# A Mamba-style mixer, MoE FFN and attention on one core: order of the sum-of-squares matmul and of the residual, and the place of the FFN weight load

**Profiler page.** The page is one execution under the profiler, slowest core; times in us unless marked ns, Lnnn a source line. Parts: engine busy times, 40 slices in busy tenths (PEclk is TensorE's granted clock), DMA queues, the critical chain, the costliest instruction groups (busy, mean ns, idle before and its releaser), DMA issues. The chain is left out here.

```text
span 2746.5 us, 42314 instructions
## 1 busy us (share of the span) xinstructions
PE 2537.2 (92%) x14144; PEld 1770.3 (64%) x14144; DVE 1924.8 (70%) x3759; ACT 1452.7 (53%) x3497; POOL 392.4 (14%) x448
## 2 busy tenths in 40 slices
PE   3579999999999999999999999996989889999799
PEld 2467777777776777776777677764874534444488
DVE  5367878777787787787877887865556467676354
ACT  2265656556657566566666565643223346666311
POOL 2101111111111111110110110122220011111121
PEclk7799999999999999999999999998999989999899
DMA  2322232223223223223323223212013111110000
GB/s 91 97 59 65 66 90 67 62 69 89 64 61 97 63 68 90 59 71 88 67 65 88 67 64 84 68 26 88 0 74 124 66 47 41 36 40 25 1 12 19
DMA packets 195003, 172.68 MB, mean 63 GB/s; under 512 B 31264, under 2 KB 157296, under 8 KB 193136
## 3 DMA queue, kind: packets, MB, share of 16 engines
q1 hardware_dynamic: 189344, 168.13, 22.3%
q10 hardware_dynamic: 5456, 2.00, 0.3%
HBM read 151.70 MB, written 18.38 MB: 62 GB/s over the span
## 5 line engine op out<-in xcount | busy, mean ns | idle before, releaser
L487 PE MATMUL bank<-xh,wh 128*128 128x512 f32 x1152 | 467.4, 406 | 49.4 <-DVE wl L838 33.6
L694 ACT ACTIVATE xch<-bank,pk 128x64 f32<-128x64 f32 x1024 | 219.9, 360 | 530.0 <-PE bank L569 528.9
L617 PE MATMUL bank<-wo,yt 128*128 128x512 f32 x1024 | 452.1, 594 | 16.7 <-issue 13.8
L487 PE MATMUL bank<-xl,wh 128*128 128x512 f32 x1152 | 452.3, 393 | 0.0
L487 PE MATMUL bank<-xh,wl 128*128 128x512 f32 x1152 | 452.2, 393 | 0.0
L812 DVE SCALAR_TENSOR_TENSOR cacc<-raw,cwh,cacc 128x512 f32<-128x512 f32 x480 | 360.5, 751 | 44.4 <-ACT cacc L796 32.9
L617 PEld LDWEIGHTS bank<-wo,yt 128*128 128x128 f32 x1024 | 192.9, 190 | 238.1 <-issue 235.3
L487 PEld LDWEIGHTS bank<-xh,wh 128*128 128x128 f32 x1152 | 218.4, 190 | 97.6 <-DVE wl L838 34.4
L487 PEld LDWEIGHTS bank<-xh,wl 128*128 128x128 f32 x1152 | 218.1, 189 | 47.7
L487 PEld LDWEIGHTS bank<-xl,wh 128*128 128x128 f32 x1152 | 218.7, 190 | 40.3
L2043 ACT ACTIVATE at_PT<-bank 128x512 f32<-128x512 f32 (+3 forms) x384 | 167.4, 498 | 118.3 <-PE bank L1958 113.8
(11 more groups left out here) (246 smaller groups left out, 4637.6 us busy)
## 6 DMA issues: line engine op xcount, KB each, us to landing
xn<-w_hs_dram SPq DMA_DIRECT2D x112, 256.0 KB, 2.7
EC<-ecum_scratch SPq DMA_DIRECT2D x112, 256.0 KB, 8.6
xn<-w_gate_dram SPq DMA_DIRECT2D x80, 256.0 KB, 3.0
wo<-w_out_dram SPq DMA_DIRECT2D x8, 2048.0 KB, 9.1
rawx<-w_gate_dram SPq DMA_DIRECT2D x48, 256.0 KB, 3.1
rawx<-w_hs_dram SPq DMA_DIRECT2D x48, 256.0 KB, 2.7
qk_scratch<-at_part SPq DMA_DIRECT2D x48, 256.0 KB
at_qT<-qk_scratch SPq DMA_DIRECT2D x32, 192.0 KB, 2.6
```

The source lines that it names most:

```text
L487: mm = nc.tensor.matmul(BA[bank][:, :], w[:, s, k, :], x[:, k, tok], start=(k == 0 and m == 0), stop=(k == KC - 1 and m == 2))
L617: mm = nc.tensor.matmul(BA[b][:, :], yt[:, j * P:(j + 1) * P], wo[:, j, :], start=(j == 0), stop=(j == JT - 1))
L694: o = nc.scalar.activation(xch[:, hh * HP:(hh + 1) * HP], BT[1 - u][:, i * HP:(i + 1) * HP], ACT.Copy, scale=pk[:, h, c, O_DT + hh:O_DT + ...
```

**Starting point.**

- median of 3 runs: 2751.07 us (2749.75 to 2751.44)
- profiled execution: 2748.32 us, span 2746.5 us
- TensorE, VectorE, ScalarE, GpSimd busy: 92%, 70%, 53%, 14% of the span
- mean granted TensorE clock: 0.967
- TensorE idle between 200 and 1720 us, all releasers: 12.1 us before L617 (issue, 7 times), 3.4 us before L525 (ScalarE em L711, 7 times)
- last sum-of-squares matmuls of the mixer: 1863.50 and 1879.22 us
- last multiplication by EC of the mixer (L886): 1865.11 us
- load of wgu, of wd (3584 and 1792 KB), issue to landing: 11.4 us, 15.2 us

**Computes.**

```python
def mixer(x, ...):                      # _L0_attn_a_ref
    proj = einsum('bsd,ed->bse', x, in_proj_w)          # gate, hBC, dt
    hBC = silu(conv1d(hBC, conv_w) + conv_b)            # hs, B, C
    ...                                                 # chunked scan: Y_diag + Y_off + hs * D
    g = y * silu(gate)
    gg = g.reshape(b, s, G, INTER // G)                 # G = 8 groups
    var = mean(gg * gg, axis=-1, keepdims=True)
    gg = gg * rsqrt(var + EPS)
    out = gg.reshape(b, s, INTER) * norm_w
    return einsum('bsi,oi->bso', out, out_proj_w)

def ffn(hid, ...):                      # 16 experts, top 2, all computed and weighted
    logits = x @ gate_w.T
    ...
    h = silu(x @ g.T) * (x @ u.T)
    return einsum('bei,hei,be->bh', h, d_r, w)

x = x + mixer(layernorm(x))
x = x + ffn(layernorm(x))
x = x + attention(layernorm(x))
x = x + ffn(layernorm(x))
```

**Patch.** Three things. The sum-of-squares matmul is issued behind the output projection in every slot, where it was ahead of the last convolution tile in the slots that have such tiles. The residual of the slot before is added behind y on VectorE, ahead of it before. The FFN weight tiles get the addresses of xh, xl, rawx, wh and wl, which are free after the mixer's last projection tile, and SyncE requests them in slot 6 of the last group, behind the request for the last decay; the block that requested them is gone. In the FFN the wait for `rev` moves from the start of VectorE's program to the first use of it.

```diff
+        with ExitStack() as ahead:
+            wgu = sb(ahead, "wgu", [P, KC, 2, F])
+            wd = sb(ahead, "wd", [P, FT, C])
+            wr = sb(ahead, "wr", [P, KC, E])
+        FW = (wgu, wd, wr, s_w, s_wd)
...
-        with nc.Block() as block:
-            @block.sync
-            def _(sp):
-                sp.dma_start(wr[:, :, :], A["gate_w"]).then_inc(s_w, 16)
-                sp.dma_start(wgu[:, :, :, :], A["w_gu"]).then_inc(s_w, 16)
-                sp.dma_start(wd[:, :, :], A["w_down"]).then_inc(s_wd, 16)
+        sb(top, "wgu_kept", [P, KC, 2, F])
+        sb(top, "wd_kept", [P, FT, C])
+        sb(top, "wr_kept", [P, KC, E])
...
@@ mixer: mask is allocated behind wl now
@@ pe_slot
             for r in range(len(mine)):
-                if r == len(mine) - 1:
-                    pe_squares(pe, g, z, last)
                 tile(r)
...
             mm.then_inc(pe_out.sem, 1)
-            if not mine:
-                pe_squares(pe, g, z, last)
+            pe_squares(pe, g, z, last)
@@ dv_slot
             if not last:
                 dv_small(dve, *nxt)
-            if z > 0:
-                dv_residual(dve, g, z - 1, OUT_BANK[z - 1])
             pe_out.wait(dve, n)
...
                 o.then_inc(dv_yd.sem, 1)
+            if z > 0:
+                dv_residual(dve, g, z - 1, OUT_BANK[z - 1])
@@ slot_loads
                     step, mine = tiles_of(g, z)
+                    if end and z == NT - 2:
+                        wgu, wd, wr, s_w, s_wd = FW
+                        pe_P.wait(sp, LAST_TILE)
+                        sp.dma_start(wr[:, :, :], A["gate_w"]).then_inc(s_w, 16)
+                        sp.dma_start(wgu[:, :, :, :], A["w_gu"]).then_inc(s_w, 16)
+                        sp.dma_start(wd[:, :, :], A["w_down"]).then_inc(s_wd, 16)
@@ ffn, VectorE
-                dve.wait_ge(s_rev, 1 if first_use else 2)
-
...
                     V = nc.vector
+                    if isinstance(z, int) and z == 0:
+                        dve.wait_ge(s_rev, 1 if first_use else 2)
```

More of the change, by code:

```diff
@@ L108, in build @@
         turned = sem(top, "turned")
[L111 to L115, removed]
         s_w, s_wd = sem(top, "d_ffn"), sem(top, "d_ffn_down")
-        with nc.Block() as block:
-            @block.sync
-            def _(sp):
-                sp.dma_start(wr[:, :, :], A["gate_w"]).then_inc(s_w, 16)
-                sp.dma_start(wgu[:, :, :, :], A["w_gu"]).then_inc(s_w, 16)
-                sp.dma_start(wd[:, :, :], A["w_down"]).then_inc(s_wd, 16)
+        with ExitStack() as ahead:
[3 more added lines that the diff above has]
+        FW = (wgu, wd, wr, s_w, s_wd)
+        mixer(nc, A, FW, xr, ident, identb, nhalf, stat, mv, rstd, xn, BANK, pack_dram, rows_dram, ecum_dram, skip_dram, sb, sig, sem, turned, debug)
+        sb(top, "wgu_kept", [P, KC, 2, F])
+        sb(top, "wd_kept", [P, FT, C])
+        sb(top, "wr_kept", [P, KC, E])
         SG = {}
-        FW = (wgu, wd, wr, s_w, s_wd)
         ffn(nc, A, FW, SG, xr, ident, nhalf, stat, mv, rstd, xn, BANK, sb, sig, sem, "f1")
@@ L145, in _, with mixer @@
                 sp.wait_ge(s, 16)
-def mixer(nc, A, xr, ident, identb, nhalf, stat, mv, rstd, xn, BANK, pack_dram, rows_dram, ecum_dram, skip_dram, sb, sig, sem, turned, debug):
+def mixer(nc, A, FW, xr, ident, identb, nhalf, stat, mv, rstd, xn, BANK, pack_dram, rows_dram, ecum_dram, skip_dram, sb, sig, sem, turned, debug):
     with ExitStack() as ctx:
@@ L159, in mixer @@
         xl = sb(ctx, "xl", [P, KC, T], F32R)
-        mask = sb(ctx, "mask", [P, P])
         rawx = sb(ctx, "rawx", [P, KC, P])
@@ L163, in mixer @@
         wl = sb(ctx, "wl", [P, WR, KC, P], F32R)
+        mask = sb(ctx, "mask", [P, P])
         wo = sb(ctx, "wo", [P, JT, C])
```

**Forecast.** TensorE was taken to bound the mixer, a ScalarE-cast, VectorE-subtract chain the step into the FFN. Load -10.8, second FFN -1, squares -2, residual +1.5 summed to -12.3 us: 2738.5 us, range 2731 to 2743.

**Effect.** Change in run time: -0.21%.

| | before | changed |
|---|---|---|
| median | 2750.71 us of 11 runs (2747.59 to 2754.42) | 2744.95 us of 11 runs (2742.95 to 2748.89) |
| ratio | | 0.9979, 95% interval 0.9970 to 0.9988 |
| profiled execution: time, span | 2748.32, 2746.5 us | 2743.82, 2741.9 us |
| TensorE, VectorE, ScalarE, GpSimd busy | 92%, 70%, 53%, 14% | 93%, 71%, 53%, 14% |

The change makes the kernel 0.2% faster, 5.8 us, about half of what was forecast; the time lies just above the forecast range. First the boundary between mixer and FFN, in the timeline of the changed kernel (start, duration, engine, line, operation; in brackets the idle time before and its releaser). It answers to the earlier trace rows.

What follows compares the result with a forecast made beforehand.

Steps and rivals of the forecast that it cites:

- the first gate matmul starts 10.8 us earlier: Between mixer and FFN: early weight load lets ScalarE cast from about 1882 us, first gate matmul near 1893.5, 10.8 us earlier.
- The absolute start, 1893.5 us: At the FFN's start: predicted time of the first gate matmul, against 1904.33 us before.
- the load goes out at 1851 us and lands by 1866 us: Late mixer: weight load goes out around 1851 us, lands by about 1866, ahead of the mixer's end at 1881.4.
- the second FFN gives 1 us by the later wait for rev: Second FFN: weights already in place, VectorE's front ahead of the subtraction; the later wait for rev gives 1 us.
- the sum-of-squares matmul costs 0.03 us less behind the projection, 2 us in all: Mixer slots with convolution tiles: no broken stream of projection matmuls, perhaps 0.03 us each, some 1 to 2 us over 45 slots.
- the residual costs 0.4 us in each of the last four slots and nothing elsewhere: Mixer VectorE: 0.74 us residual delays the gate product; TensorE waits only in the last four slots, 0.4 us each, 1.5 us.
- a gain of 0.5: Mixer reorderings together: squares counted as -2 us, residual as +1.5 us.
- The forecast's own sum: Whole kernel: -10.8 - 1 - 2 + 1.5 = -12.3 us, taken as 2738.5 us.

**Why the prediction was half right: the load paid, the reorderings took it back in two slots of eight.**

**The main cause of the measured outcome.** The early load of the FFN weights gains about 11 us (10.5 us of it seen between mixer and FFN in the trace): with it alone, both orders old, the kernel took 2739.6 us against 2751.1. The two reorderings in the mixer give about half of it back: the changed kernel took 2744.95 us, and its mixer ended at 1890.05 us instead of 1882.42 with the old orders and the same load. With the old order in slots 0 and 7 alone the kernel took 2738.0 us.

**The forecast that the first gate matmul starts 10.8 us earlier: right in size for the stretch between mixer and FFN.** From the mixer's last instruction to the first gate matmul it took 22.93 us before, 12.44 us in the changed kernel and 12.49 us with the load alone, 10.5 us less. What is left is ScalarE's cast, VectorE's subtraction and, in the changed kernel, GpSimd's f_xl beside it (below). The absolute start, 1893.5 us, was missed by 9 us (1902.49), nearly all of it the mixer.

**The forecast that the load goes out at 1851 us and lands by 1866 us: too early, without consequence.** It went out at 1860.66 us, 9.7 us later than forecast, 8 of them because the mixer's last slot 6 itself came later (with the load alone it was 1853.54 us), and wgu needed 21.6 us to land, not 11.4, so it was there at about 1882, still 8 us ahead of its use. It stands behind the request for the last decay on the same queue, and a load of 32 KB between them took 12.5 us, where it took 1.7 us before, and landed 0.17 us behind the decay (1872.53 and 1872.36 us); that the decay's transfer holds them up is inferred from this.

**The forecast that the second FFN gives 1 us by the later wait for rev: wrong, 0.** The second FFN took 153.58 us before and 153.61 us after. Its statistics started 1.18 us after the start of attention's last addition before and 1.01 us after it now, so only 0.17 us of waiting could go there (VectorE had waited 0.48 us for rev, and 3.04 us in the first FFN), and none of it reached the end.

**The forecast that the sum-of-squares matmul costs 0.03 us less behind the projection, 2 us in all: wrong in sign.** No row gave the 0.03 us. Slots 1 to 6 did not change with both orders new, and slot 0 grew by 0.46 us in each of seven groups, 3.2 us (in the very first slot of the mixer it was 34.8 and 34.9 us with the squares behind the projection and 34.4 to 34.5 us with them ahead of the last tile there). In slot 0 TensorE waits for ScalarE ahead of the last convolution tile and ahead of the projection, and the squares had been done in the first of these waits for nothing; behind the projection they take 0.37 us of their own, and the matmul behind them takes 0.08 us more. The forecast had the wait in hand, 12.1 us before the output projection in 7 slots, but priced the squares only by how they join the stream of matmuls.

**The forecast that the residual costs 0.4 us in each of the last four slots and nothing elsewhere, where TensorE has tiles to do: the step that failed most.** Three of those four slots did not change (16.02 us each, from one first multiplication by EC to the next), for in them TensorE does not wait for the gate product. Only the very last has that wait, which went from 2.87 to 3.36 us, and it cost some 0.7 us with a slightly longer projection. But slot 7 of every group, which has gate tiles only, grew by 0.55 us (0.69 in the last one that is followed by a group), 4.0 us in all. The path runs over three engines: residual, gate product and convolution tile on VectorE, tanh and then relu on ScalarE, head differences on TensorE, whose wait went from 0.48 to 1.01 us. The page before showed the end of this path, 3.4 us of waits of L525 for ScalarE's relu, 7 times 0.5 us: one place per group without slack. With the residual alone put back ahead of y the slot was 19.00 us again.

**The sum.** In the trace the reorderings cost 7 x 0.46 + 4.0 + 0.7 = 7.9 us where the forecast had a gain of 0.5; the mixer of the changed kernel ends 7.6 us later than that of the kernel with both orders old. By the medians it is 5.3 us, and by the two profiled executions 4.2. There the rest is clock behind the mixer, in code that is the same in both: the first FFN took 139.2 us at a granted clock of 0.99 in the changed kernel and 140.8 us at 0.97 in the other, and attention 542.9 us against 544.8 (0.89 and 0.88 in its first 110 us). Whether the executions without a trace differ in the same way is open. The forecast's own sum gives 2738.8 us (2751.07 - 12.3), not 2738.5, which changes nothing here.

**A coupling that the forecast did not see.** With the residual behind y but the squares ahead of the last tile, the kernel took 2751.75 us: slots 1, 2 and 5, which kept their length in the changed kernel, grew by 0.33 us each, 23 slots in all, since TensorE waited there for the folded squares. So the squares behind the projection do pay, but only for what the residual behind y does to VectorE.

**What to carry to other kernels.**

On the engine that sets the time, a small piece of work was free here only inside a wait, so before moving one, list each kind of slot with its own waits: here 12.1 us before one line and 3.4 us before another, 7 times each, marked the two slots of eight in which TensorE waits for another engine, and these were the two that lost. Average slack (VectorE waiting 3.4 us at the slot's start) said nothing on the path that goes over another engine's queue behind it. When several edits go in together, time them apart: the load alone is worth twice the whole change (11.5 against 5.8 us by the medians). And look at the granted clock before a difference in an unchanged stage is called noise or gain.

**What the runs showed of the hardware.**

With the residual behind y, a shift of 0.5 us in VectorE's order, 23 collisions with GpSimd were turned round. The subtraction for wl (two inputs in SBUF) takes 0.69 us alone and 2.16 us when it starts 0.29 us behind GpSimd's xd; when it starts first, xd takes 2.21 us instead of 1.91. The later one waits for nearly the whole of the earlier: xd ends at 883.65 + 1.91 = 885.56, and the subtraction at 886.10, 0.54 us later. The Trainium skill, page "SBUF — State Buffer", section "Who interferes with whom", states that a VectorE instruction with two SBUF inputs contends with a GpSimd instruction that reads SBUF and that "Issue order, not op shape, decides who blocks"; the traces agree, with both orders seen.

The same two engines met at the FFN's start: in the changed kernel GpSimd's f_xl took 4.53 us, until VectorE's last subtraction for f_wgu_lo was over, and was what released the first gate matmul; with the load alone VectorE's subtraction took 8.90 us instead of 7.83 and released it itself. The gap came out the same, 12.44 and 12.49 us.

The clock of the mixer's last slot was granted at 0.90 to 0.91 in the kernel before, the changed one and the one with both orders old, and at 1.00 in the one with the old order in slots 0 and 7 alone. TensorE waited for the gate product there in all of them, 3.36 us in the changed kernel and 2.87 us in the three others, so its wait alone does not tell the one from the others. The last slot at 1.00 was 1.7 us shorter (14.77 against 16.46 us with both orders old).

Attention, with the same code everywhere, took 542.9 to 545.9 us in six profiled executions. Laid over each other, the six drift apart in the first 200 us of it, by up to 3.2 us, most of it where one has TensorE at half its clock (1.2 in place of 2.4 GHz) and the other has not; from there they run alike to 0.2 us until the last 30 us. In the first 26 us the granted clock was 0.67 in the kernel before, 0.74 in the changed one, which was 1.49 us ahead there, and 0.80 with both orders old, which was 3.05 us ahead.
